# Rotary turns by a partition shuffle, GpSimd steps at other places, and the maxima turned earlier in the slot

**Trace summary.** One profiled execution on the slowest core, in us unless ns is written; L12 is line 12 of the kernel. 1 busy time (PEld: TensorE's weight loads), 2 busy tenths in 40 slices (PEclk: granted clock), 3 DMA queues, 4 the chain that ended last, 5 costly groups with the idle time before them and its releaser, 6 DMA issues.

```text
span 490.5 us, 9349 instructions
## 1 busy us (share of the span) xinstructions
PE 418.8 (85%) x2827; PEld 209.1 (43%) x2827; DVE 404.0 (82%) x1616; ACT 308.9 (63%) x599; POOL 228.1 (47%) x411
## 2 busy tenths in 40 slices
PE   5448987998999999899999989999988965999563
PEld 4233444464545546344554644555444432434121
DVE  6968756898898789788878978887986876996997
ACT  1002684788678769867876986887777432543871
POOL 3142573567466356746635674543433210000895
PEclk9955988999999999999999999999999999999998
DMA  8770143035027004402701440270001010100122
GB/s 261 213 174 2 49 135 76 34 115 113 21 78 182 25 33 131 99 20 77 182 25 45 126 110 2 97 162 24 2 1 64 2 43 0 43 23 21 43 65 86
DMA packets 28434, 36.85 MB, mean 75 GB/s; under 512 B 2144, under 2 KB 24224, under 8 KB 26912
## 3 DMA queue, kind: packets, MB, share of 16 engines
q1 hardware_dynamic: 27312, 34.68, 25.4%
q10 hardware_dynamic: 1072, 1.57, 1.3%
HBM read 19.41 MB, written 16.78 MB: 74 GB/s over the span
## 4 chain that ended last, share of the span: by engine, by line
PE 53%; DVE 23%; ACT 8%; issue 7%; DMA 5%; POOL 1%; SPq 1%; POOLq 1%; DVEq 1%; ACTq 0%
PE PVB L494 11%; PE ROWB L469 10%; PE CHB L482 9%; PE MB L526 6%; PE MB L502 4%; PE MB L536 4%; ACT YS L736 4%; DVE JUNK L938 3%; DMA YS<-parts_scratch 3%; PE ROWB L628 3%; DVE YS L1229 2%; PE CHB L628 2%; DVE CHB L1229 2%; PE MB L515 2%; DVE X L1235 2%
## 5 line engine op out<-in xcount | busy, mean ns | idle before, releaser
L938 DVE CUSTOM_DVE_ANT_0 JUNK<-ROWB,TRI 128x384 bf16<-128x384 f32 (+3 forms) x512 | 221.7, 485 | 41.7 <-PE ROWB L469 38.2
L736 ACT ACTIVATE YS<-CHB 128x512 f32<-128x512 f32 x320 | 172.9, 612 | 44.0 <-PE CHB L482 43.7
L858 POOL TENSOR_SCALAR_AFFINE_SELECT YS<-YS 128x256 f32<-128x256 f32 x256 | 102.4, 410 | 147.2 <-ACT YS L736 139.4
L469 PE MATMUL ROWB<-YS 96*128 96x384 bf16 (+3 forms) x512 | 122.2, 312 | 13.1 <-DVE MX L938 7.1
L482 PE MATMUL CHB<-YS 104*128 104x384 bf16 (+3 forms) x512 | 116.4, 303 | 7.4 <-ACT YS L736 5.0
L494 PE MATMUL PVB<-YS,VP 128*32 128x512 f32 (+3 forms) x1024 | 95.2, 446 | 5.1 <-POOL YS L858 5.1
L469 PEld LDWEIGHTS ROWB<-YS 96*128 96x128 bf16 x512 | 43.8, 100 | 89.9 <-DVE MX L938 47.1
L696 ACT ACTIVATE YS<-MB 8x1024 bf16<-8x1024 bf16 x32 | 32.5, 1017 | 57.4 <-PE MB L515 57.4
L482 PEld LDWEIGHTS CHB<-YS 104*128 104x128 bf16 x512 | 46.0, 98 | 41.7 <-ACT YS L736 17.6
L494 PEld LDWEIGHTS PVB<-YS,VP 128*32 128x32 f32 x1024 | 35.1, 109 | 31.7 <-POOL YS L858 17.5
L938 DVE DVE_READ_ACCUMULATOR2_ANT MX<- 128x1 f32 x512 | 42.2, 82 | 0.0
(11 more groups left out here) (131 smaller groups left out, 520.0 us busy)
## 6 DMA issues: line engine op xcount, KB each, us to landing
YS<-parts_scratch SPq DMA_DIRECT2D x28, 384.0 KB, 6.7
parts_scratch<-PARTS SPq DMA_DIRECT2D x15, 384.0 KB, 2.4
parts_scratch<-PARTS SPq DMA_DIRECT2D x15, 256.0 KB, 2.1
X<-in_x SPq DMA_DIRECT2D x8, 256.0 KB, 5.4
xn_scratch<-XN2S SPq DMA_DIRECT2D x8, 256.0 KB, 2.0
XS<-xn_scratch SPq DMA_DIRECT2D x8, 256.0 KB, 2.6
out<-X SPq DMA_DIRECT2D x8, 256.0 KB, 2.3
parts_scratch<-PARTS SPq DMA_DIRECT2D x15, 128.0 KB, 1.7
```

The costliest lines, as they stand in the source:

```text
L469: last = pe.matmul(ROWP[BANK[u]][:, col:col + keys], QP[par][0:ROWS_K, pair, P * qb:keys], KZ[par][i % 2][0:ROWS_K, pair, 0:keys], start=T ...
L736: act.activation(PT[s % 2][:, c, :], CH[BANK[c]], ACT.Exp).then_inc(exp_done, 1)
L858: pool.affine_select(out=v, in_=v, pattern=[[0, 2], [1, P]], compare_op=ALU.is_ge, fill=0.0, base=0, channel_multiplier=-1).then_inc(causa ...
L938: last = dve.tensor_tensor_reduce(out=JUNK[BANK[u]][:, col:col + n], in0=ROWP[BANK[u]][:, col:col + n], in1=TRI[:, T - n:T], scale=1.0, sc ...
```

**Timings so far.**

| what | value |
|---|---|
| median of 3 runs | 493.18 us (491.93 to 494.08) |
| the profiled execution's own time | 492.21 us |
| its span, first to last instruction | 490.5 us |
| mean granted TensorE clock | 0.962 |
| PE busy | 418.8 us, 85% |
| DVE busy | 404.0 us, 82% |
| ACT busy | 308.9 us, 63% |
| POOL busy | 228.1 us, 47% |

**Task.**

```python
def _rotate_half(x):                       # pairs (x1, x2) -> (-x2, x1)
    x1, x2 = (x[..., 0], x[..., 1])
    return jnp.stack((-x2, x1), axis=-1).reshape(...)
def _apply_rope(x, cos, sin):
    return x * cos[None, None] + _rotate_half(x) * sin[None, None]
...
q, k, v = jnp.split(layernorm(x) @ W_attn, 3, axis=-1)     # 16 heads of 8
q, k = _apply_rope(q, cos, sin), _apply_rope(k, cos, sin)
att = softmax(where(causal, q @ k^T / sqrt(8), -inf))
x = x + (att @ v) @ W_proj
x = x + ffn(layernorm(x))      # gates by 8 Sinkhorn steps, top 64 tokens for
                               # each expert, each expert a 128 x 128 matrix
```

**Patch.**

- `qs` and `ks` are gone. DVE multiplies q by the cosines into `TC[w]` as before, and then copies the same bank through `stream_shuffle` into `TS[w]`, which exchanges partition i and i + 16 within each 32 (that is d with d ^ 1). POOL's `rotate` first multiplies `TS[w]` by the signed sines and drains, then adds. `TC` and `TS` are doubled, one pair for q and one for k. The first batch's start-up code keeps its four projections.
- ("mx", 0) goes from behind ("u", 3) to behind ("u", 2), so in front of v3 and u3.
- In `EXTRAS`: `xnT` of the batch after next goes from (3, 1) to (2, 4), its `q` from (3, 2) to (3, 0); `xn2T` of the batch before goes from (2, 4) to (3, 1), its `logits` from (3, 0) to (3, 2). In the first batch `k` goes from (0, 4) to (0, 3).
- `rotate` of q goes from slot 3's c7 to its u2; its first cut from slot 0's x0 to slot 3's c1, the second from c1 to x0, the third from x3 to c1; the subtractions between them likewise. POOL's fourth tile of `normalize_x` goes from slot 2's c7 to its c4, its `rstd` for the second norm from slot 1's x3 to slot 2's x0, and ACT's `normalize_x2` from slot 2's w9 and v1 to its c1 and c6.
- Two of the eight tiles `OH` keep space of their own, six lie over `PARTS`.

```diff
 STEP = [("w", 8), ("n", 0), ("n", 1), ("v", 0), ("u", 0), ("w", 9), ("x", 0), ("u", 1), ("u", 2),
-        ("v", 3), ("u", 3), ("mx", 0), ("v", 1), ("v", 2), ("u", 4), ("c", 0), ("x", 1), ("u", 5),
+        ("mx", 0), ("v", 3), ("u", 3), ("v", 1), ("v", 2), ("u", 4), ("c", 0), ("x", 1), ("u", 5),
         ("c", 1), ("u", 6), ("c", 2), ("x", 2), ("u", 7), ("c", 3), ("c", 4), ("c", 5), ("x", 3),
         ("ot", 0), ("c", 6), ("u", 8), ("c", 7), ("u", 9), ("x", 4)]
...
-EXTRAS = {(0, 1): ("k", 1), (0, 2): ("ks", 1), (1, 1): ("yT", -1), (1, 2): ("proj", -1), (1, 3): ("v", 1),
-          (2, 4): ("xn2T", -1), (3, 0): ("logits", -1), (3, 1): ("xnT", 2), (3, 2): ("q", 2), (3, 3): ("qs", 2)}
-ROTATE = {(3, "c", 7): (0, 2), (0, "c", 4): (1, 1)}
-CUT = {(0, "x", 0): (0, 0, 1), (0, "c", 1): (0, 1, 1), (0, "x", 3): (0, 2, 1),
+EXTRAS = {(0, 1): ("k", 1), (1, 1): ("yT", -1), (1, 2): ("proj", -1), (1, 3): ("v", 1),
+          (2, 4): ("xnT", 2), (3, 0): ("q", 2), (3, 1): ("xn2T", -1), (3, 2): ("logits", -1)}
+TURN = [i ^ 16 for i in range(32)]
+ROTATE = {(3, "u", 2): (0, 2), (0, "c", 4): (1, 1)}
+CUT = {(3, "c", 1): (0, 0, 2), (0, "x", 0): (0, 1, 1), (0, "c", 1): (0, 2, 1),
        (1, "x", 0): (1, 0, 1), (1, "v", 1): (1, 1, 1), (1, "c", 1): (1, 2, 1)}
-SUBTRACT = {(0, "u", 2): (0, 0, 1), (0, "c", 1): (0, 1, 1), (1, "u", 2): (1, 0, 1), (1, "u", 3): (1, 1, 1)}
-NORMALIZE = {(2, "u", 1): (0, 3, 2), (2, "c", 7): (3, 4, 2)}
+SUBTRACT = {(3, "c", 5): (0, 0, 2), (0, "u", 2): (0, 1, 1), (1, "u", 2): (1, 0, 1), (1, "u", 3): (1, 1, 1)}
+NORMALIZE = {(2, "u", 1): (0, 3, 2), (2, "c", 4): (3, 4, 2)}
...
-FIRST_EXTRAS = {(0, 1): ("xnT", 1), (0, 2): ("q", 1), (0, 3): ("qs", 1), (0, 4): ("k", 1), (1, 0): ("ks", 1), (1, 3): ("v", 1)}
-FIRST_ROTATE = {(0, "c", 4): (0, 1), (1, "u", 2): (1, 1)}
+FIRST_EXTRAS = {(0, 1): ("xnT", 1), (0, 2): ("q", 1), (0, 3): ("k", 1), (1, 3): ("v", 1)}
+FIRST_ROTATE = {(0, "c", 4): (0, 1), (0, "x", 4): (1, 1)}
...
-RSTD2_AT = (1, "x", 3)
-NORMALIZE2 = {(2, "w", 9): (0, 2), (2, "v", 1): (2, 4)}
+RSTD2_AT = (2, "x", 0)
+NORMALIZE2 = {(2, "c", 1): (0, 2), (2, "c", 6): (2, 4)}
...
-        OH = [sb(f"OH{i}", [P, T], BF16) for i in range(8)]
+        OH = [sb(f"OH{i}", [P, T], BF16) for i in range(2)] + [PARTS[w][:, i, :] for w in range(2) for i in range(3)]
...
             def rotate(w, b):
-                pool.wait_ge(misc_free, BANK_TURN[("qs", "ks")[w], b] + 1)
+                pool.wait_ge(misc_free, BANK_TURN["qk"[w], b] + 1)
+                pool.nop(nofuse=True)
+                pool.tensor_tensor(TS[w][:, :], TS[w][:, :], ROPE[:, 2 * w + 1, :], ALU.mult)
+                pool.drain()
                 if not (isinstance(b, int) and b == 0):
                     pool.wait_ge(part[w], 3 * b)
-                pool.tensor_tensor(RES[w][:, :], TC[:, :], TS[:, :], ALU.add).then_inc(resid[w], 1)
+                pool.tensor_tensor(RES[w][:, :], TC[w][:, :], TS[w][:, :], ALU.add).then_inc(resid[w], 1)
...
-            def turn(b, name, i, w, dst):
-
-                if i % 2 == 0:
-
-                    if w == 1:
-                        dve.wait_ge(resid[0], 3 * b + 1)
-                    elif not (isinstance(b, int) and b == 0):
-                        dve.wait_ge(resid[1], 3 * b - 2)
+            def turn(b, name, w):
+
+                if b > 0:
+                    dve.wait_ge(resid[w], 3 * b - 2)
                 dve.wait_ge(misc_full, BANK_TURN[name, b] + 1)
-                dve.tensor_tensor(dst[:, :], MB[:, :], ROPE[:, i, :], ALU.mult).then_inc(misc_free, 1)
+                dve.tensor_tensor(TC[w][:, :], MB[:, :], ROPE[:, 2 * w, :], ALU.mult)
+                dve.stream_shuffle(TS[w][:, :], MB[:, :], TURN).then_inc(misc_free, 1)
```

More of the change, by code:

```diff
@@ L214, in build @@
         RSTD = sb("RSTD", [P, B * TB])
-        TC = sb("TC", [P, T])
-        TS = sb("TS", [P, T])
+        TC = [sb(f"TC{w}", [P, T]) for w in range(2)]
+        TS = [sb(f"TS{w}", [P, T]) for w in range(2)]
         RES = [sb(f"RES{w}", [P, T]) for w in range(2)]
@@ L528, in q @@
             def q(b): project(b, "q", WQKV[:, 0:C])
-            def qs(b): project(b, "qs", WSWAP[:, 0:C])
             def k(b): project(b, "k", WQKV[:, C:2 * C])
-            def ks(b): project(b, "ks", WSWAP[:, C:2 * C])
             def by_tiles(b, name, src, weight, n):
@@ L549, in logits @@
             def logits(b): by_tiles(b, "logits", XN2S, WGATE[:, :], E)
-            extras = {"xnT": xn_transposed, "q": q, "qs": qs, "k": k, "ks": ks, "v": v,
+            extras = {"xnT": xn_transposed, "q": q, "k": k, "v": v,
                       "yT": y_transposed, "proj": proj, "xn2T": xn2_transposed, "logits": logits}
@@ L981, in clip_logits @@
                                   MB[:, 0:TB * E], CLIP_EPS, None, ALU.max).then_inc(misc_free, 1)
-            extras = {"q": lambda b: turn(b, "q", 0, 0, TC), "qs": lambda b: turn(b, "qs", 1, 0, TS),
-                      "k": lambda b: turn(b, "k", 2, 1, TC), "ks": lambda b: turn(b, "ks", 3, 1, TS),
+            extras = {"q": lambda b: turn(b, "q", 0), "k": lambda b: turn(b, "k", 1),
                       "proj": add_attention, "logits": clip_logits}
@@ L1009, in first_turn @@
                     dve.wait_ge(resid[0], 1)
-                last = dve.tensor_tensor((TC, TS)[i % 2][:, :], FIRSTB[i], ROPE[:, i, :], ALU.mult)
+                last = dve.tensor_tensor((TC, TS)[i % 2][0][:, :], FIRSTB[i], ROPE[:, i, :], ALU.mult)
                 if i % 2 == 1:
@@ L1015, in first_sum @@
                 dve.wait_ge(first_turned, w + 1)
-                dve.tensor_tensor(RES[w][:, :], TC[:, :], TS[:, :], ALU.add).then_inc(resid[w], 1)
+                dve.tensor_tensor(RES[w][:, :], TC[0][:, :], TS[0][:, :], ALU.add).then_inc(resid[w], 1)
             def first_cut(w, i):
```

**Predicted.** PE (busy 85%) and DVE (82%) together bound the kernel, neither alone. Five steady batches at -1.7 us (-8.5), batch 6 -1.9, batch 7 -1.0, batch 0 -0.5: -11.9 from 492.2, plus 1.0 for the median, 481 us; range 471 to 489.

**After the run.** The kernel now needs 1.0% less time.

| | before | after |
|---|---|---|
| median | 493.63 us (491.93 to 494.1) | 487.28 us (485.77 to 488.55, 4 runs) |
| ratio, 95% interval | | 0.9895 [0.9869, 0.9921] |
| the profiled execution's own time, and its span | 492.21, 490.5 us | 488.55, 486.8 us |

A forecast was written before the change was run, and what follows sets the result against it.

The forecast's parts named there:

- The two cancel: Slot 1: zeroings 1.25 us later behind k's multiply, chunk 4 1.3 us sooner without ks; 0, between -0.2 and +1.2.
- the rotation of k collides: Rival, slots 0 and 1: k's rotation holds L949 and delays v3's zeroings; -0.6 a batch, 488 us, chance 0.14.
- Slot 2: Waits of 0.64 on POOL and 0.4 on ACT go, new xnT wait up to 0.6; -0.8 us, +0.1 to -1.5.
- Moved earlier, mx: Slots 0 to 2: the earlier transposition costs up to 0.2 us and removes an equal wait of u3; zero.
- Slot 3: Extras change by -0.95 us, the transposition's hold behind q's turn adds 1.05; +0.2 taken, between -0.6 and +1.0.
- Slot 0: ks leaves, DVE limits the return to 0.2; unit 3's 0.74 wait goes, 0.15 small waits; -1.1 us, -0.7 to -2.2.
- the signs of being wrong: Profile after: PE still gapless behind k, v3 of slot 1 waiting for POOL, or the shuffle's row over 1 us.
- The ends: Batches outside the steady five: batch 6 -1.9 us, batch 7 -1.0, batch 0 -0.5.
- PE alone: Rival, whole kernel: PE alone is the bound; -3.0 a batch, -18 in all, 475 us, chance 0.20.
- The shuffle at 1.3 us: Rival, DVE in slots 0 and 3: shuffle costs 0.65 us more; -0.4 a batch, 487 us, chance 0.06.
- the hold beyond 3.4 us: Rival, slot 3: mx behind q's turn makes a loss beyond 3.4 us; 497 us at 4.3, chance 0.06.
- The rule of the shared ports: DVE's two-port modes and GpSimd hold shared ports; 14 more GpSimd instructions, by it alone some 4 us worse.

The follow-up runs named there:

- e4: The kernel before with only qs and ks replaced by the shuffle and the multiply, every other step in its old place; 496.2 us, ratio 1.0072.
- e12: The changed kernel with mx behind u3, two xnT tiles earlier, ACT's third q cut and normalize_x2 later, k's rotation behind slot 0's c3; 477.5 us.
- e2: The changed kernel without GpSimd's multiply by the signed sines and its drain, part of the rotation left out; 483.1 us, one run.
- e9: The kernel before with the shuffle in place of qs and ks at the old places, without the multiply and its drain; 484.9 us, one run.
- e3: The changed kernel with rstd and normalize_x2 of the second norm back at their old places; 487.1 us, ratio 0.9895.
- e11: The kernel before with only the transposition of the maxima (mx) moved in front of v3 and u3; 484.7 us, ratio 0.9824.
- e13: The kernel before with shuffle and multiply for qs and ks at the old places, plus mx in front of v3; 488.3 us, ratio 0.9895.
- e5: The changed kernel with GpSimd's xnT tiles split otherwise, two behind slot 0's u3 and two behind slot 2's u1; 483.1 us, ratio 0.9815.

**Why the forecast was half right.**

A steady batch was to gain 1.7 us and gained 0.13. The 1.57 that are missing lie in slot 1 (0.81), slot 2 (0.53) and slot 3 (0.37), and slot 0 gave 0.14 more than forecast. The direction is right in part by luck: the two projections out, with the multiply in, make the kernel slower by themselves (e4), and one of the two things that turn it, the early transposition, was booked at zero.

**Slot 1, "The two cancel" (0, measured +0.81), is the step that failed most.** The multiply was to push the zeroings back 1.25 us, and chunk 4 to come 1.3 earlier after k. It came 0.49 earlier. TensorE's timeline before, k's projection in a usual batch, and GpSimd's, its rotation:

```profile
180.34 1.02 PE L526 MATMUL MB<-XNT,WQKV 128*128 128x512 f32 x2
...
185.40 1.28 POOL L842 TENSOR_TENSOR RES<-TC,TS 128x512 f32<-128x512 f32 x1
```

and TensorE's after, the same projection:

```profile
221.86 1.02 PE L527 MATMUL MB<-XNT,WQKV 128*128 128x512 f32 x2
```

That is 5.06 us before (5.42 in the odd batch of the earlier trace rows) and 4.57 after, with the rotation's start at 226.43: ks has gone, but ACT, behind its cut of q, now holds PE 0.60 in that stretch, and DVE would hold it next (e12). The two terms that were to cancel were 1.4 and 0.5. And the rotation met L948, 0.55 us there and not 0.22. e2 puts the multiply at 0.75 us of this slot, e4 and e9 at 0.77 in the old places. The upper end that I had for it (+1.2) was the better value. The rival "the rotation of k collides" had the mechanism (v3's zeroings late by the multiply's length, L949 held), and its 488 us is close to the measured time, in part by luck, since its -0.6 a batch is far from -0.13, and the 488 holds by what lies outside the steady batches; in the kernel after the cost lies in the negation and the transposition that waits for it (0.42) more than in v3 (0.21).

**Slot 2 (-0.8, measured -0.27).** The waits that I read were real and are gone, but the reasons given were not theirs. Moving `rstd` and `normalize_x2` is worth 0 (e3). The early transposition gives -0.77 (e11, e13), and the tile of xnT takes 0.50 back (e5). I named that last wait in the forecast and then took a value that leaves no room for it.

**Moved earlier, mx ("Zero", measured -1.16 alone in e11, -1.03 in e13).** I looked only at whether PE would wait for the maxima. I didn't follow the copy on ACT and the exponentials behind it.

**Slot 3 (+0.2, measured +0.57).** The hold was right: 1.06 us, "about 1.0" forecast. The term -0.95 was too large, for taking qs from a PE without a gap returned 0.30 (e4): DVE and ACT stood right behind it. -0.30 + 0.87 is the 0.57.

**Slot 0 (-1.1, measured -1.24).** Right in size and in its steps. From k's projection to the next v0 the slot gives 0.42 (5.53 before, 5.11 after, e4 and e9 alike; 0.35 forecast with the small waits), and up to k's projection 0.81 (5.31 and 4.50; 0.74 forecast). L948 there takes 0.36 and not 1.02, and unit 3's wait is gone. The moved rotation of q gives 1.02 (e13 against after); 0.53 of that is what its multiply costs slot 0 in the old place (e4 against e9). Who is next behind ks was half right: the rows show ACT first (0.60) and DVE behind it (e12); the wait of about a microsecond for DVE's maxima in units 0 or 1 of slot 1, named as a sign, did not come. Of the signs of being wrong, v3 of slot 1 waiting for POOL did (0.21).

**The ends.** Batches 1 to 5 gave -1.4 us (-8.5 forecast), and only half of that is the steady batch's 0.13: the rest is three slots of before that ran 0.3 to 0.4 long (10.65, 10.79, 11.20) against one of after (9.83), which no edit explains. Batch 6 gave -1.5 (-1.9 forecast), batch 7 -1.8 (-1.0), and the end +0.3. The runs with the parts apart split the two batches: in batch 6 the projections with the multiply cost 0.8 (e4), the early transposition gives 1.0 (e13) and the moved steps 1.3; in batch 7 it is 0, 0.8 and 1.0. So the steps that cost 0.35 in a steady batch pay where slot 2 has no xnT and slot 3 no q. In batch 0, up to the first v0 of batch 1, the profiled execution lost 0.7 (-0.5 forecast); of that the last section tells. In the sum +0.7 - 1.4 - 1.5 - 1.8 + 0.3 = -3.7, the difference of the two spans. The other 2.7 us between the medians lie in executions without a trace, and stay open.

**PE alone** would have been 475 us: excluded by e4, where PE has those matmuls less and the time is longer. **The shuffle at 1.3 us** is excluded by its row, **the hold beyond 3.4 us** by the 1.06. Two of the rivals' sums don't fit each other: -0.6 a batch was made 488 us, and -0.4 a batch, the smaller gain, 487 us. Nothing measured hangs on it.

**The rule of the shared ports** ("SBUF — State Buffer", "SBUF: two separate sides", in the Trainium skill). The traces agree with it in kind: L948 takes 0.36 and 0.55 us and ends within 0.04 us of the end of GpSimd's 128 x 512 tensor_tensor, against 0.22 beside the zeroings in slot 1 before, where a hold hardly shows. The 4 us that it would have added can't be told from the queue's price, since e2 and e9 take the multiply away for both. Where the zeroings wait behind it, e4's row of 1.01 us shows the queue as the larger part.

**What to carry to other kernels.**

Work taken from the busiest of engines that follow each other within a microsecond gives back only the gap to the next one (here 0.76 of some 2 us, and 0.13 in the end); before pricing a removal, read for each engine how long it has been without a gap there, and read it in more than one batch: the wait of 0.33 us that the forecast used stood in one of six. An instruction added to an engine that is half idle is not free if anything is queued behind it (here it cost half its length): follow the queue behind it to the first result that another engine waits for, and don't set against it a gain in time that a third engine can take away. And a step whose result goes through a second engine's queue (transpose, copy, exponential) is priced at that engine's start and not at its own.
